# The head of a recurrent layer with a mixture of low-rank maps: own buffers for twelve inputs, six tiles' q and k first, and the weights' product in one stretch

**Trace summary.** How to read it: one execution, slowest core, us unless ns; L and a number is a source line. 1 busy time by engine, 2 the same in 40 slices (tenths; PEclk the granted TensorE clock), 3 DMA queues, 4 the chain that set the end, 5 groups by cost and what they waited for, 6 DMA issues and landing times.

```text
span 575.3 us, 10598 instructions; the slowest of 8 cores (563.8 to 575.3 us)
## 1 busy us (share of the span) xinstructions
PE 521.9 (91%) x2824; PEld 239.5 (42%) x2824; DVE 386.7 (67%) x734; ACT 308.3 (54%) x544; POOL 250.6 (44%) x202
## 2 busy tenths in 40 slices
PE   0479789798999999999999999999999997899996
PEld 0234334353444444444444444444444443344442
DVE  1525675677778787888777777777777556546534
ACT  1232443434466767666766565656666656556521
POOL 5210104560355544444444445555555445487232
PEclk9969899798999999999999999999999999899999
DMA  7999597232434544444445554445333333353331
GB/s 150 216 209 194 124 193 195 82 111 81 139 112 140 149 128 122 137 141 143 143 117 147 148 148 148 147 144 150 113 110 111 111 111 111 110 147 148 128 130 73
DMA packets 25566, 78.49 MB, mean 136 GB/s; under 512 B 7074, under 2 KB 7202, under 8 KB 24740
## 3 DMA queue, kind: packets, MB, share of 16 engines
q1 hardware_dynamic: 22196, 62.60, 34.5%
q0 software_dynamic: 3312, 15.21, 13.5%
HBM read 70.33 MB, written 16.91 MB: 152 GB/s over the span
## 4 chain that ended last, share of the span: by engine, by line
PE 69%; DVE 9%; DMA 8%; issue 7%; ACT 4%; POOL 1%; DVEq 1%; ACTq 0%; SPq 0%; POOLq 0%
PE bank L336 24%; PE bank L415 20%; PE bank L432 12%; DMA xb<-x 4%; PE bank L392 3%; DMA pzs<-bkc 2%; DMA pzb<-pzs 2%; DVE pt L821 2%; PE bank L328 2%; PE bank L459 2%; DVE area L887 2%; PE bank L437 2%; PE bank L452 1%; PE bank L366 1%; PE bank L469 1%
## 5 line engine op out<-in xcount | busy, mean ns | idle before, releaser
L261 POOL TENSOR_TENSOR area<-area 128x1024 f32<-128x1024 f32 x31 | 73.1, 2358 | 201.6 <-DVE area L767 201.6
L432 PE MATMUL bank<-wb_h,xnt_h 128*128 128x512 bf16 x512 | 120.9, 379 | 0.0
L415 PE MATMUL bank<-wvo_h,xnt_h 128*128 128x512 bf16 x512 | 118.8, 385 | 0.3
L288 POOL TENSOR_TENSOR pzb<-pzb,bkc 128x1024 f32<-128x1024 f32 x32 | 75.3, 2355 | 13.3 <-DMA pzb<-pzs 13.3
L415 PEld LDWEIGHTS bank<-wvo_h,xnt_h 128*128 128x128 bf16 x512 | 50.2, 99 | 58.1 <-issue 6.1
L432 PEld LDWEIGHTS bank<-wb_h,xnt_h 128*128 128x128 bf16 x512 | 48.4, 98 | 55.3
L336 PE MATMUL bank<-wq_h,xnt_h 128*128 128x512 bf16 x256 | 65.0, 400 | 4.9 <-DVE area L887 4.9
L291 POOL TENSOR_SCALAR_AFFINE_SELECT pzb<-pzb 128x1024 f32<-128x1024 f32 x32 | 64.4, 2013 | 6.2 <-POOL pzb L288 6.2
L887 DVE TENSOR_TENSOR area<-bank,bbc 128x512 f32<-128x512 f32 x64 | 42.6, 683 | 32.0 <-PE bank L437 31.1
L336 PE MATMUL bank<-wk_h,xnt_h 128*128 128x512 bf16 x256 | 62.2, 389 | 0.0
L336 PE MATMUL bank<-wal_h,xnt_h 128*128 128x512 bf16 x256 | 60.5, 379 | 0.0
(11 more groups left out here) (112 smaller groups left out, 710.3 us busy)
## 6 DMA issues: line engine op xcount, KB each, us to landing
pzb<-pzs SPq DMA_DIRECT2D x32, 512.0 KB, 3.9
area<-x SPq DMA_DIRECT2D x32, 512.0 KB, 3.4
out<-area SPq DMA_DIRECT2D x31, 512.0 KB, 6.0
xb<-x SPq DMA_DIRECT2D x21, 512.0 KB, 5.6
xb<-x POOLq DMA_DIRECT2D x11, 512.0 KB, 10.9
wv_h<-wv POOLq DMA_DIRECT2D x2, 1024.0 KB, 18.2
wo_h<-wo POOLq DMA_DIRECT2D x2, 1024.0 KB, 17.5
wb_h<-wb POOLq DMA_DIRECT2D x2, 1024.0 KB, 13.0
```

What stands on the lines that cost most here:

```text
L261: e.tensor_tensor(xr(j), xr(j), tb(j), op=ALU.add).then_inc(s_o, 1)
L288: e.tensor_tensor(t, t, bkc[:, b:b + 8].unsqueeze(1).to_broadcast([128, 128, H]), op=ALU.add).then_inc(s_arg, 1)
L415: ins = e.matmul(bank[4 + hf][:], xnt(j, kk), wvo_h[:, co:co + 512], start=(kk == 0), stop=(kk == KCH - 1))
L432: e.matmul(bank[6 + hf][:], xnt(j, kk), wb_h[:, co:co + 512], start=(kk == 0), stop=False)
```

**Old kernel.**

- time, median of 3 runs: 574.31 us (574.14 to 576.23)
- profiled execution: 576.84 us
- its span, slowest core: 575.3 us (cores: 563.8 to 575.3)
- PE busy: 521.9 us (91%)
- DVE, ACT, POOL busy: 386.7, 308.3, 250.6 us
- PE share of the chain that ended last: 69%

**Task.**

```python
xn = layernorm(x)                                  # x: 16 x 2048 x 1024
q, k = xn @ W_q.T, xn @ W_k.T                      # 8 heads of 64
b = (q * k).sum(-1) / 8                            # per head
a = -softplus(xn @ W_alpha_w.T + W_alpha_b).sum(-1)
v = xn @ W_v.T                                     # kept as sign and log magnitude
# per step and head: state = exp(a_t) * state + exp(b_t) * v_t
#                    z     = exp(a_t) * z     + exp(b_t)
#                    y_t   = sum over heads of state / z
s = y @ W_o.T
gating = softmax(xn @ router_w.T + router_b).astype(bfloat16)
g = silu(xn @ base_w.T + base_b + 2 * sum_e gating_e * (xn @ lora_A) @ lora_B_e)
x = x + s * g
```

**Patch.** HEAD goes from 4 to 6. The inputs of the first twelve tiles get places of their own: three in `xb`, three in `pzb`, three in `area`, and the last three in `xb` again; each has its semaphore. SyncE issues the first three, GpSimd's queue the others, and wv, wo and wb are issued behind them in three steps. The blocks of `vo` leave stages 6 to 9 and follow each other at the end of stage 9; their evictions do too. The router of the tiles ahead of the lag writes bank 0 and no longer bank 3, which with bank 1 holds the transposes. Two softplus buffers and two alpha banks alternate in the head. A first use of Ln stands at the start of ScalarE's program. The eviction of the gates moves from the beginning of an odd stage to the end of the even stage before it, and in the last ten stages `u` stands ahead of the gates and the decays. The names `area`, `pzb` and `wstf` are buffers that are used later in the kernel, so some first uses get a wait.

```diff
-HEAD = 4
+HEAD = 6
...
-        srm = area[:, 2 * D:2 * D + 128]
+        srm = wstf[:, 0:128]
+
+
+        def xbuf(i):
+            if 3 <= i < 6:
+                return pzb[:, (i - 3) * D:(i - 2) * D]
+            if 6 <= i < 9:
+                return area[:, (i - 3) * D:(i - 2) * D]
+            return xb[:, (i % 3) * D:(i % 3 + 1) * D]
...
-            return bank[0] if i == 0 else bank[5]
+            return bank[4] if i < HEAD and i % 2 == 0 else bank[5]
+
+        def al(i):
+            return q_sb if i < HEAD and i % 2 == 1 else al_sb
 
         def xT_bank(i):
-            return B1h if i < HEAD and i % 2 == 1 else B3h
+            return B1h if i < L and i % 2 == 1 else B3h
+
+        def rm_bank(i):
+            return bank[0] if i < L else bank[3]
...
-                if i >= 3:
-                    e.wait_ge(s_xn, i - 2)
-                e.dma_start(xb[:, (i % 3) * D:(i % 3 + 1) * D], dx[s, r, :]).then_inc(s_xhead[i % 3], 16)
-
-            load_x(0)
+                if i >= 9:
+                    e.wait_ge(s_xn, i - 8)
+                e.dma_start(xbuf(i), dx[s, r, :]).then_inc(s_xhead[i], 16)
+
+            e.memset(sg[:], 1.0).then_inc(s_const, 1)
             load_w("wq", dwq, wq_h, 0)
             load_w("wq", dwq, wq_h, 1)
-            load_x(1)
             e.memset(idf[:], 0.0).then_inc(s_const, 1)
-            e.wait_ge(s_const, 1)
+            e.wait_ge(s_const, 2)
             e.affine_select(out=idf[:], in_=idf[:], compare_op=ALU.not_equal, fill=1.0, base=0,
                             pattern=[[-1, 128]], channel_multiplier=1).then_inc(s_const, 1)
-            e.wait_ge(s_const, 2)
+            e.wait_ge(s_const, 3)
             e.tensor_copy(idh[:], idf[:]).then_inc(s_const, 1)
             e.memset(rbx[:], 0.0).then_inc(s_const, 1)
-            load_x(2)
+            for i in range(3, HEAD):
+                load_x(i)
...
             load_w("wk", dwk, wk_h, 0)
             load_w("wk", dwk, wk_h, 1)
...
-            load_x(3)
             load_w("wal", dwal, wal_h, 0)
+            load_w("wal", dwal, wal_h, 1)
...
-            load_x(4)
-            load_w("wal", dwal, wal_h, 1)
-            load_x(5)
+            for i in range(HEAD, NXH):
+                load_x(i)
+
+            e.wait_ge(s_qsb, 1)
             load_w("wv", dwv, wv_h, 0)
-            load_x(6)
             load_w("wv", dwv, wv_h, 1)
+            e.wait_ge(s_qsb, HEAD)
+            load_w("wo", dwo, wo_h, 0)
+            load_w("wo", dwo, wo_h, 1)
+            e.wait_ge(s_prod, HEAD)
+            load_w("wb", dwb, wb_h, 0)
+            load_w("wb", dwb, wb_h, 1)
...
-                if 2 <= st < 6:
-                    load_x(st + 5)
-                if 2 <= st < 4:
-                    load_w("wo", dwo, wo_h, st - 2)
-                if 4 <= st < 6:
-                    load_w("wb", dwb, wb_h, st - 4)
...
-                if i > HEAD:
+                    e.wait_ge(s_const, 4)
+                if i > L + 1:
 
                     e.wait_ge(s_lg, i - 1)
                 elif i >= 2:
-                    e.wait_ge(s_xnt, i - 1)
+                    e.wait_ge(s_xnt, i - 1 if i <= L else i)
...
                     e.wait_ge(s_wab, 3)
+                    e.wait_ge(s_qsb, HEAD)
                 elif i == 1:
                     e.wait_ge(s_prod, HEAD)
                 else:
-                    e.wait_ge(s_eal, i)
+                    e.wait_ge(s_eal, i - 1 if i < HEAD else i)
...
-                e.wait_ge(s_xnt, min(max(i, HEAD - 1) + 2, NS))
-                if i > 0 and (i < HEAD or i == NS - 1):
+                if i >= L:
+
+                    e.wait_ge(s_xnt, min(i + 2, NS))
+                if i > 0 and (i < L or i == NS - 1):
                     e.wait_ge(s_lg, i)
                 for kk in range(KCH):
-                    ins = e.matmul(bank[3][:, 0:16], xnt(i, kk), rm_h[:, kk * 16:(kk + 1) * 16],
+                    ins = e.matmul(rm_bank(i)[:, 0:16], xnt(i, kk), rm_h[:, kk * 16:(kk + 1) * 16],
...
-                        e.wait_ge(s_eal, 1)
+                        e.wait_ge(s_lg, L)
+                    else:
+                        e.wait_ge(s_xnt, L)
...
             xT(0)
             for i in range(HEAD):
-                xT(i + 1)
+                if i + 1 < HEAD:
+                    xT(i + 1)
                 q(i)
             for i in range(HEAD):
                 k(i)
@@ -510,13 +524,14 @@
                 i, j = st, st - L
                 if HEAD <= i < NS:
                     q(i)
-                    if i + 1 < NS:
-                        xT(i + 1)
+                if HEAD <= i + 1 < NS:
+                    xT(i + 1)
+                if HEAD <= i < NS:
                     k(i)
-                for kb in vo_blocks(st)[0:1]:
-                    vo(kb)
                 if i < NS:
                     alpha(i)
+                else:
+                    u(j)
 
                 if st % 2 == 0 and 0 <= st // 2 - 2 < NP:
                     gates(st // 2 - 2)
@@ -524,14 +539,14 @@
                     ab_rows(st // 2 - 1)
                 if st % 2 == 1 and 0 <= st // 2 - 1 < NP:
                     back(st // 2 - 1)
-                if i < NS and j < 0:
+                if i < NS and j >= 0:
+                    u(j)
+                if i < NS:
                     rm(i)
-                for kb in vo_blocks(st)[1:2]:
-                    vo(kb)
+                if st == L - 1:
+                    for kb in range(KCH):
+                        vo(kb)
                 if j >= 0:
-                    u(j)
-                    if i < NS:
-                        rm(i)
                     base(j)
...
+                if i >= 2:
+                    e.wait_ge(s_av, i - 1 if i <= HEAD else i)
+                e.activation(out=al(i)[:], in_=al_bank(i)[:], func=AF.Exp).then_inc(s_eal, 1)
                 e.wait_ge(s_eal, i + 1)
-                e.activation(out=al_sb[:], in_=al_sb[:], func=AF.Ln, bias=1.0).then_inc(s_sp, 1)
+                e.activation(out=al(i)[:], in_=al(i)[:], func=AF.Ln, bias=1.0).then_inc(s_sp, 1)
...
+            e.wait_ge(s_const, 1)
+            e.activation(out=sg[:, 1:2], in_=sg[:, 0:1], func=AF.Ln).then_inc(s_tab, 1)
             ln_rstd(0)
             ln_rstd(1)
             xnt_out(0)
             ln_rstd(2)
             xnt_out(1)
             for i in range(HEAD):
+                if i + 3 < HEAD:
+                    ln_rstd(i + 3)
                 q_out(i)
-                if i + 3 <= HEAD:
-                    ln_rstd(i + 3)
-                if i + 2 <= HEAD:
+                if i + 2 < HEAD:
                     xnt_out(i + 2)
             e.wait_ge(s_rmd, 16)
             e.activation(out=rm_h[:], in_=srm, func=AF.Copy).then_inc(s_rmh, 1)
@@ -655,18 +675,14 @@
                 i, j = st, st - L
                 if HEAD <= i < NS:
                     q_out(i)
-                if HEAD < i + 2 < NS:
+                if HEAD <= i + 2 < NS:
                     ln_rstd(i + 2)
-                if HEAD <= i < NS - 1:
+                if HEAD <= i + 1 < NS:
                     xnt_out(i + 1)
-                for kb in vo_blocks(st)[0:1]:
-                    vo_out(kb)
                 if j >= 2 and j % 2 == 0:
                     state_out(j // 2 - 1)
                 if i < NS:
                     softplus(i)
-                for kb in vo_blocks(st)[1:2]:
-                    vo_out(kb)
                 if j >= 0:
                     u_out(j)
                 if 0 <= st - 6 < NS:
@@ -675,13 +691,16 @@
                     decays(st // 2 - 1)
                 if st % 2 == 1 and 0 <= (st - 3) // 2 < NP:
                     gate_exp((st - 3) // 2)
+                if st == L - 1:
+                    for kb in range(KCH):
+                        vo_out(kb)
...
             def gates_out(p):
                 e.wait_ge(s_gT, p + 1)
+
+                e.wait_ge(s_abT, min(p + 2, NP))
                 if p >= RG:
...
+                if w == 0:
+
+                    e.wait_ge(s_rmh, 1)
...
             norm(0)
             ln_stats(1)
             norm(1)
-            wab_parts()
-            for i in range(2, HEAD + 1):
+            for i in range(2, HEAD):
                 ln_stats(i)
                 norm(i)
+            wab_parts()
             for i in range(HEAD):
                 qk(i)
-                bq(i)
+                if i < 4:
+                    bq(i)
             for st in range(NS + L + 1):
                 i, j = st, st - L
-                if HEAD < i + 2 < NS:
+                if HEAD <= i + 2 < NS:
                     ln_stats(i + 2)
                 if st % 2 == 0 and 0 <= st // 2 - 2 < NP:
                     back_out(st // 2 - 2)
-                if st % 2 == 1 and 0 <= (st - 5) // 2 < NP:
-                    gates_out((st - 5) // 2)
                 if j >= 2 and j % 2 == 0 and j // 2 - 1 < NP - 1:
                     new_state(j // 2 - 1)
                 if 0 <= j - 1 < NS:
@@ -913,30 +936,30 @@
                     w_sum(st - 7)
```

(81 more changed lines are left out.)

**Outcome.** Slower: a run takes 2.2% more time than it did.

The changed kernel takes 587.32 us (586.78 to 588.72, 4 runs) against 574.54 us before on the same chip, a ratio of 1.022 (95% interval 1.0193 to 1.0248): it is slower. Its profiled execution took 586.78 us; the spans of its cores are 582.3 to 585.2 us, where those of before were 563.8 to 575.3 us.

A forecast was written before the change was run, and what follows sets the result against it. TensorE was taken to bound the kernel from the first base product on. In the head, 46 us, 64 us of stages and 28 us of weights' product put the first u near 138 us, 14 us sooner: 560 us, between 547 and 571.

The forecast's parts named there:

- the head: Stretch up to the first product with the combined weights, which starts at 152.74 us before; the change was to act only there.
- six tiles' q and k are done at 46 us: Start of the kernel: twelve buffers end the inputs' waits for a norm; 20 us first inputs, 23.5 us TensorE, plus slack.
- stages 0 to 9 take 64 us: Six alphas and four whole stages, taken at 64 us instead of 33 us of products, paced by VectorE and the decay chain.
- the product 28 us behind them: The weights' product after these stages: eight blocks at 3.45 us each, 28 us together.
- the first u at 138 us: First product with the combined weights, expected near 138 us, 14 us sooner than before, with nothing later giving this back.
- the sum: Terms up to the first product with the combined weights: 46 us, then 64 us of stages, then 28 us of weights' product.
- The two hops of the first decays through memory: Transfers of the decays to memory and back before ScalarE can go on, in stages 4 to 9: 13.98 us and 12.28 us.
- The other side: Slower case, 0.08: weights' product no longer fills hop waits, its evictions stand behind the fourth tile's exponentials; first u 158 us, 580 us.

**Why the prediction was wrong.**

It forecast 560 us, faster; the kernel takes 587.32 us, 1.022 of the time before. The main cause is where the change puts the weights' product: all eight blocks follow stage 9, when the pipeline has nothing left to wait for. With the product alone moved there, the kernel before took 588.06 us, 1.0234 of its time; with the product moved back into stages 6 to 9, the changed kernel took 575.12 us, 1.0006 of the time before.

- **That the loss or gain lies in the head: right.** From the first u to the end of the span it is 422.6 us before and 422.7 us after, and 422.6 to 423.6 us in every variant that was run.

- **That the inputs would stop waiting, so that six tiles' q and k are done at 46 us: right, but worth little by itself.** The first alpha starts at 43.9 us after, with twelve projections done, and started at 46.8 us before, with eight; the alpha of the fifth tile starts at 56.6 us after and 66.4 us before. Of these 9.9 us only 5.0 us are left when the first decays go to memory (63.3 and 68.4 us), and with the product back in its stages the first u came 2.1 us sooner than before (150.6 and 152.7 us). TensorE's wait for normalised tiles fell from 24.3 to 15.8 us, and the time went into waits for ScalarE and VectorE.

- **That stages 0 to 9 take 64 us, with the product 28 us behind them and the first u at 138 us: wrong, and this is the step that failed.** The stages took from 43.9 to 125.7 us, so 82 us: the product started 15.7 us later than the 110 us of the sum (46 + 64). It took 29.95 us, 2 us more. And between it and the first u stand the q, k, alpha and transpose of stage 10, which the sum had left out: 6.9 us from 155.7 to 162.5 us. 138 + 15.7 + 2 + 6.9 is the measured 162.5 us, but for rounding.

- **Why 64 us were too few: the product had been filling waits.** Before, stages and product together took 99.7 us (46.8 to 146.6 us). The sum has 92 us for the two, so the stages were to become 36 us shorter, more than the 28 us of the product that leaves them; no row gives the 64 us. With the product back in stages 6 to 9 and the rest of the change kept, stages and product together took 100.1 us (44.3 to 144.4 us), against 82 us for the stages alone: inside them it had added 18 us, behind them it costs 30 us. Before, three of its eight blocks were done by about 100 us, while the stages waited for the first decays to come back from memory, and TensorE was busy for 11.97 us of the 15 us from 90 to 105 us; after, for 3.17 us. At its new place TensorE works alone: from 135 to 150 us VectorE is busy for 3.46 us, ScalarE for 2.39 us, GpSimd not at all. As one piece at the end of stage 6, over that wait, the same product let the kernel take 575.62 us, 1.0003 of the time before. So the price is that of the place, about 12 us of the product's 30 us, and not that of one piece.

- **The two hops of the first decays through memory: their sum was right, their parts were not.** The prediction used 13.98 us to memory and 12.28 us back, 26.3 us; after, they took 21.07 and 4.44 us, 25.5 us. So the hops are not what made the 64 us too few. But the way to memory is longer than it need be: with the load of wb, the weights of `base`, issued at stage 9 it took 8.9 us, the product started 9.2 us sooner, at 116.5 us, and cores 0 to 3 were 8.4 us faster (medians of 575.9 and 584.3 us). Even then the stages took 72.6 us. The early load hides the gain of the other parts: with the product back in stages 6 to 9 the kernel is level with the one before, and with wb later as well it takes 567.43 us, 0.9875 (0.985 to 0.9901).

- **The other side, 580 us with the first u at 158 us, had the mechanism right:** the product no longer fills the waits, and its evictions stand behind them. It was given 8 in 100.

What stays open: what sets the 72.6 us that the stages take with wb issued later. The traces show a chain through all engines, in the changed kernel 31 us from the first exponentials of the weights at 94.5 us to the product, and no run took it apart. Whether the hop would also come sooner with wb left early and the loads of lb and bb put behind it (the last section has them) was not run. The switch of the router to another bank and the two softplus buffers were not tried alone.

**What to carry to other kernels.**

A block of work that needs nothing from the stage beside it is worth most where that stage waits; before it is moved, look in the timeline at what its engine would do there without it. Count it as exposed if, at its new place, no other engine and no transfer is at work on what the next stage waits for. And a bulk load that is not needed for long can still cost: wb was issued at 45.4 us for a use at 166 us, and with it issued later the small transfer that held the stages landed 12 us sooner.

**What the runs showed of the hardware.**

The hop to memory is two transfers of 4 KB, issued by SyncE at 63.3 us, and it landed at 84.8 us. Two things stood in its way in the changed kernel. The first is SyncE's own queue: ahead of the hop it has lb and bb, 1 MB (start us, us of the issue).

```profile
57.03 0.56 SPq L994 DMA_DIRECT2D area<-lb  x1
57.63 0.58 SPq L995 DMA_DIRECT2D area<-lb  x1
58.27 1.01 SPq L996 DMA_DIRECT2D bbc<-bb  x1
63.34 0.98 SPq L1009 DMA_DIRECT2D pzs<-bkc  x2
```

bb landed 20.7 us after its issue, at 79.0 us. The second is wb on GpSimd's queue, 4 MB in memory (issues, and time to landing):

```profile
L223 POOL DMA_DIRECT2D wb_h<-wb x2: 532/540/547, 45.4 to 45.9; - x2
...
DMA to landing us min/median/max: 33.4/36.1/38.7
```

Its second half lands at 45.9 + 38.7 = 84.6 us. The packets that each queue moved (q0 is GpSimd's, q1 SyncE's; packets, MB, share of the DMA engines) are these, first from 62 to 77 us, then from 78 to 81 us:

```profile
q0 software_dynamic: 267, 1.95, 79.8%
q1 hardware_dynamic: 267, 0.96, 21.0%
...
q0 software_dynamic: 62, 0.50, 97.7%
q1 hardware_dynamic: 63, 0.00, 2.9%
```

The two queues moved as many packets as each other, whatever their size. wb's have 8 KB, bb's and lb's 4 KB, and the hop's 8 KB go in 256 packets of 32 bytes. In the trace the last 4 KB packet of bb starts at 77.65 us and the first packet of the hop at 77.75 us, the last at 84.25 us: 14 us of the hop are the loads ahead of it on its own queue, which shared the engines with wb, and 7 us its own small packets, at first one for each 8 KB packet of wb. With wb issued at stage 9 (core 1 of that run) bb landed at 71.9 us, wo, the last load on GpSimd's queue then, at 70.7 us, the hop's packets moved from 68.1 to 71.5 us, and it landed at about 72.5 us.

The Trainium skill, page "DMA: Bandwidth & Descriptors", section "Queues, rings and completion order", says that a DMA engine serves the queues that it has work for in turn, a packet at a time. The trace agrees: 267 packets of either queue from 62 to 77 us, and 62 and 63 from 78 to 81 us.

The cores of the kernel before differ by the same hop. On the core with the shortest span (563.8 us) SyncE issued it and then could read it back like this:

```profile
65.49 0.81 SPq L986 DMA_DIRECT2D pzs<-bkc  x2
71.35 0.82 SPq L993 DMA_DIRECT2D pzb<-pzs  x2
```

That is 5.9 us, against 14.4 us on a core with the longest span (68.36 to 82.78 us, span 575.3 us). Nothing of SyncE's own was ahead of the hop on either core (lb and bb had landed by 62.3 us); its packets moved from 68.4 to 70.2 us on the first, and from 72.8 to 81.5 us on the second, where GpSimd's loads ran beside them all the time (from 72.8 to 81.6 us 294 packets of GpSimd's queue and 287 of SyncE's). The first u came at 140.4 us against 152.7 us: one program, 11.5 us of span between its cores.
